# Two quantised feed-forward phases on one core: transposes moved from TensorE to the DMA crossbar, rounding split between two engines, down product reordered

## What was changed

The diff passes `crossbar=True` to both feed-forward phases. The transposes of xq and hq are then transfers that SyncE issues from SBUF to SBUF, all on one queue, hq in two parts; their copies out of PSUM by ScalarE go away, and xqT has two buffers. Exceptions stay on TensorE: the first x tile, the last hq of d, and the transposes of yn. GpSimd rounds only the first half of hq, ScalarE the second. In d (`skew`) the down product of row n-2 runs between the two halves of row n's gate and up products, and x is normalised by ScalarE from row 2 on with a bias that GpSimd forms. In b VectorE's order is changed, and GpSimd takes the moments of y before it rounds x.

```diff
@@ -713,18 +713,22 @@
     t = Tensors(nc, stack, phase)
     if biased:
         HELD.pop("softmax_attention")(t, lambda area, ident, up_free: ffn_program(
-            nc, d, t, width, biased, ternary, src, dst, w_scale, area, ident, up_free))
+            nc, d, t, width, biased, ternary, src, dst, w_scale, area, ident, up_free, crossbar=True))
         return
     area = {n: t.ps(f"ps{n}", [P, 1024]) for n in (3, 1, 2, 0)}
-    ffn = ffn_program(nc, d, t, width, biased, ternary, src, dst, w_scale, [area[i] for i in range(4)])
+    ffn = ffn_program(nc, d, t, width, biased, ternary, src, dst, w_scale, [area[i] for i in range(4)], crossbar=True)
     store_last = HELD.pop("linear_attention")(ffn)
     last_rows = t.sem("last_rows")
     HELD["ffn"] = t, ffn, lambda sp: store_last(sp, last_rows), last_rows
...
     consts = t.sb("consts", [P, 5])
     half, eps, magic, minus_magic, carrier = (consts[:, i:i + 1] for i in range(5))
-    x_ln, xn, xq_f = (t.sb(n, [P, D]) for n in ("x_ln", "xn", "xq_f"))
+    x_ln, xn = (t.sb(n, [P, D]) for n in ("x_ln", "xn"))
+    xq_f = xn if crossbar else t.sb("xq_f", [P, D])
     xq = t.sb("xq", [P, D], BF16)
-    xqT = t.sb("xqT", [P, KC, P], BF16)
+    xqTs = [t.sb(f"xqT{i}", [P, KC, P], BF16) for i in range(1 + crossbar)]
+    nbias = t.sb("nbias", [P, 1]) if skew else None
     stats_moments = t.sb("stats", [P, 8])
...
@@ -780,7 +787,12 @@
 
 
     y_T = area[2][:, D:2 * D]
-    y_ps = y_T if biased else area[1][:, 0:D]
+    y_ps = area[3][:, D:2 * D] if skew else y_T if biased else area[1][:, 0:D]
+    LO = H2 // P
+    def xqT_of(n):
+        return xqTs[n % 2 if crossbar else 0]
 
...
+                tile(n, n)
+            return
+        if crossbar:
+            for n in range(B_LOOP_END):
                 tile(n, n)
             return
         for n in range(3):
...
+        def load_x(n):
+            sp.wait_ge(ln["xn"], n)
+            sp.dma_start(x_ln[:, :], x_t[n]).then_inc(loaded["x"], 16)
+        def turn_x(n):
+            sp.wait_ge(ln["xq"], n + 1)
+            if n > 1:
+                sp.wait_ge(full["up"], 2 * (n - 1))
+            sp.dma_start_transpose(xqT_of(n)[:, :, :], xq[:, :]).then_inc(turned["x"], 16)
+        def turn_hq(n):
+            if n > 0:
+                sp.wait_ge(full["y"], n)
+            sp.wait_ge(hs["hq"], n + 1)
+            sp.dma_start_transpose(hqT[:, 0:LO, :], hq[:, 0:LO * P]).then_inc(turned["lo"], 16)
+            sp.wait_ge(hs["hq1"], n + 1)
+            sp.dma_start_transpose(hqT[:, LO:HC, :], hq[:, LO * P:width]).then_inc(turned["hi"], 16)
+        def crossbar_tile(n, k):
+            front, mid, late, _, prep = parts(k)
+            if n == 0:
+                load_x(2)
+            if late:
+                sp.wait_ge(done["ynT"], n - 1)
+                sp.dma_start(d["xnT"][n - 2], ynT[:, :, :]).then_inc(storedT, 16)
+            row = n - 2 if skew else n - 1
+            if 0 <= row < NT:
+                sp.wait_ge(done["y"], row + 1)
+                sp.dma_start(out_t[row], y[:, :]).then_inc(stored, 16)
+            if n == 0 or row >= 0:
+                if row + 1 < NT:
+                    sp.dma_start(x_res[:, :], x_t[max(row + 1, 0)]).then_inc(loaded["res"], 16)
+            if skew and n == NT:
+                sp.wait_ge(done["y"], NT)
+                sp.dma_start(out_t[NT - 1], y[:, :]).then_inc(stored, 16)
+            if n == 0:
+                turn_x(1)
+            if n + 3 < NT:
+                load_x(n + 3)
+            if front and not (skew and n == NT - 1):
+                turn_hq(n)
+            if prep:
+                turn_x(n + 2)
         def tile(n, k):
             front, mid, late, _, prep = parts(k)
+            if crossbar:
+                return crossbar_tile(n, k)
             if prep:
                 sp.wait_ge(ln["xn"], n + 2)
...
+        def crossbar_front(n, k):
+            front, mid, late, _, _ = parts(k)
+            if front:
+                if n > 0:
+                    pe.wait_ge(turned["x"], 16 * n)
+                else:
+                    pe.wait_ge(done["xqT"], 1)
+                for half_no in range(2):
+                    for w, a, name in ((w_gate, 0, "gate"), (w_up, 1, "up")):
+                        if not biased and n == 0 and (half_no, a) != (1, 0):
+                            continue
+                        if n > 0:
+                            pe.wait_ge(done[name], 2 * n - 1 + half_no)
+                        if skew and n > 1 and (half_no, a) == (1, 1):
+                            pe.wait_ge(done["y"], n - 1)
+                        if not biased and n > 1 and (half_no, a) == (0, 1):
+                            pe.wait_ge(done["y"], n - 1)
+                        if not biased and n > 2 and (half_no, a) == (1, 0):
+                            pe.wait_ge(done["ynT"], n - 2)
+                        if half_no == 0 and n == 0:
+                            pe.wait_ge(loaded[name], 16)
+                        if a == 1 and n == 0 and up_free is not None:
+                            pe.wait_ge(up_free[0], up_free[1 + half_no])
+                        products(half_no, w, a, xqT_of(n)).then_inc(full[name], 1)
+                    if skew and half_no == 0 and n > 1:
+                        pe.wait_ge(done["up"], 2 * n)
...
+                        last_product(n - 2)
+            if late:
+                pe.wait_ge(lny["yn"], n - 1)
+                if front:
+                    pe.wait_ge(done["gate"], 2 * n + 2)
+                else:
+                    pe.wait_ge(done["ynT"], n - 2)
+                rows_T(n)
+        def last_product(row):
+            if row == 0:
+                pe.wait_ge(loaded["down"], 16)
+            if skew and row == NT - 1:
+                pe.wait_ge(done["hqT_lo"], 1)
+            else:
+                pe.wait_ge(turned["lo"], 16 * (row + 1))
+            for c in range(HC):
+                if c == LO:
+                    if skew and row == NT - 1:
+                        pe.wait_ge(done["hqT_hi"], 1)
+                    else:
+                        pe.wait_ge(turned["hi"], 16 * (row + 1))
+                mm = pe.matmul(y_ps, hqT[:, c, :], w_down[:, c, :], start=(c == 0), stop=(c == HC - 1))
+            mm.then_inc(full["y"], 1)
...
+            front, mid, _, _, _ = parts(k)
+            if mid and not skew:
+                if front:
+                    pe.wait_ge(done["up"], 2 * n + 1)
+                else:
+                    pe.wait_ge(done["y"], n - 1)
+                last_product(n - 1)
+            elif mid and not front:
+                pe.wait_ge(done["up"], 2 * n)
+                last_product(n - 2)
+                pe.wait_ge(hs["hq"], n)
+                hq_T(0, 8).then_inc(full["hqT_lo"], 1)
+                pe.wait_ge(hs["hq1"], n)
+                hq_T(8, HC).then_inc(full["hqT"], 1)
+                pe.wait_ge(done["y"], n - 1)
+                last_product(n - 1)
...
@@ -975,12 +1116,57 @@
             act.activation(xq_f[:, :], xn[:, :], ACT.Identity, bias=magic, scale=x_inv[:, :]).then_inc(ln["xq_f"], 1)
             if biased:
                 act.wait_ge(ln["xq_f"], n + 1)
-                if k > 0:
+                if k > 1 and crossbar:
+                    act.wait_ge(turned["x"], 16 * (n - 1))
+                elif k > 0:
                     act.wait_ge(full["xqT"], n)
                 act.activation(xq[:, :], xq_f[:, :], ACT.Identity, bias=minus_magic).then_inc(ln["xq"], 1)
...
+        def crossbar_tile(n, k, between):
+            front, mid, late, _, prep = parts(k)
+            if front:
+                if n > 0:
+                    act.wait_ge(hs["prod"] if biased else done["up"], 2 * n)
+                for half_no in range(2):
+                    if biased:
+                        act.wait_ge(done["gate"], 2 * n + half_no + 1)
+                        act.activation(hid(gate, half_no), hid(gate, half_no), ACT.Silu).then_inc(hs["silu"], 1)
+                    else:
+                        act.wait_ge(full["gate"], 2 * n + half_no + 1)
+                        act.wait_ge(ln["dq"], n + 1)
+                        act.activation(hid(gate, half_no), halves(area[2 * half_no]), ACT.Silu, scale=x_dq[:, 0:1]).then_inc(done["gate"], 1)
+                    if half_no == 0 and between is not None:
+                        between()
+            if late:
+                if n > 2:
+                    act.wait_ge(storedT, 16 * (n - 2))
+                act.wait_ge(full["ynT"], n - 1)
+                act.copy(flat(ynT), y_T).then_inc(done["ynT"], 1)
+            if skew and prep:
+                act.wait_ge(ln["nb"], n + 3)
+                act.wait_ge(ln["xq"], n + 2)
+                act.activation(xn[:, :], x_ln[:, :], ACT.Identity, bias=nbias[:, :], scale=rstd[:, :]).then_inc(ln["xn"], 1)
+            if front:
+                act.wait_ge(hs["inv"], n + 1)
+                for half_no in range(2):
```

(186 more changed lines are left out.)

## The program it belongs to

```python
def act_quant(x):
    scale = 127.0 / clip(max(abs(x), axis=-1, keepdims=True), 1e-5)
    return clip(round(x * scale), -128, 127) / scale
# layer 0, hidden width 1664, no biases; weights are ternary
gate = silu(bitlinear(x, w_gate)); up = bitlinear(x, w_up)
x = x + bitlinear(gate * up, w_down)
# layer 1, hidden width 2048, with biases
gate = silu(bit_linear(x, gate_w, gate_b)); val = bit_linear(x, val_w, val_b)
x = x + bit_linear(gate * val, out_w, out_b)
# bitlinear(x, w) = act_quant(x) @ weight_quant(w).T; the first x is layernorm(x)
```

## Baseline

| | us |
|---|---|
| median of 3 | 1754.28 (1751.76 to 1756.39) |
| profiled execution, its own time | 1753.26 |
| its span | 1751.5 |

### Profiler output for the unedited kernel

How to read it: one execution, slowest core, us unless ns; L and a number is a source line. 1 busy time by engine, 2 the same in 40 slices (tenths; PEclk the granted TensorE clock), 3 DMA queues, 4 the chain that set the end, 5 groups by cost and what they waited for, 6 DMA issues and landing times.

```text
span 1751.5 us, 29464 instructions
## 1 busy us (share of the span) xinstructions
PE 1670.3 (95%) x9988; PEld 1352.9 (77%) x9988; DVE 1283.5 (73%) x2805; ACT 1043.4 (60%) x2094; POOL 835.9 (48%) x870
## 2 busy tenths in 40 slices
PE   7999999899888999999999999999999999889997
PEld 6999999655456888988889888888888888744443
DVE  4333666488677687797878878778787777789996
ACT  4654555366566566675656656656576565556665
POOL 1111111255466546365453644635546354358886
PEclk9999999899998999999999999999999999899999
DMA  8754666522443211214212123131223311232121
GB/s 291 280 233 188 239 248 259 212 90 96 141 135 137 85 61 53 92 49 152 66 61 84 49 86 133 49 97 48 74 71 121 97 48 64 87 132 73 55 73 43
DMA packets 94082, 203.67 MB, mean 116 GB/s; under 512 B 8336, under 2 KB 42128, under 8 KB 89616
## 3 DMA queue, kind: packets, MB, share of 16 engines
q1 hardware_dynamic: 93968, 202.22, 33.0%
HBM read 157.23 MB, written 44.96 MB: 115 GB/s over the span
## 4 chain that ended last, share of the span: by engine, by line
PE 52%; DVE 7%; POOL 6%; issue 3%; ACT 1%; DVEq 0%; POOLq 0%
PE c_A L65 17%; PE c_D L65 8%; PE c_C L65 5%; PE c_B L65 5%; PE c_B L1468 3%; POOL d_h L1067 2%; PE c_C L1468 2%; PE c_C L1459 2%; PE c_D L1459 2%; PE d_ps L882 2%; PE c_A L1459 2%; PE c_B L1459 1%; DVE d_up L1136 1%; POOL d_x_res L1074 1%; DVE d_gate L1133 1%
## 5 line engine op out<-in xcount | busy, mean ns | idle before, releaser
L1635 ACT ACTIVATE c_probs<-c_probs,c_n_bias,c_q_scale 128x384 f32<-128x384 f32 (+1 forms) x256 | 192.5, 754 | 173.8 <-DVE c_n_bias L1903 172.0
L1774 POOL TENSOR_TENSOR c_k_sse<-c_k_ss,c_consts 128x2 f32<-128x2 f32 x64 | 12.5, 195 | 444.1 <-DVE c_k_ss L1858 444.0
L1914 DVE TENSOR_SCALAR c_probs<-c_probs,c_p_inv 128x384 f32<-128x384 f32 (+1 forms) x256 | 104.7, 452 | 4.6
L65 PE MATMUL c_D<-c_wq_hi,c_xnT_hi 128*128 128x512 f32 x256 | 105.8, 413 | 0.0
L65 PE MATMUL c_D<-c_wq_hi,c_xnT_lo 128*128 128x512 f32 x256 | 100.5, 392 | 0.0
L65 PE MATMUL c_D<-c_wq_lo,c_xnT_hi 128*128 128x512 f32 x256 | 99.8, 390 | 0.0
L1854 DVE TENSOR_TENSOR c_oT_lo<-c_A,c_oT_hi 128x512 fp32r<-128x512 f32 x64 | 44.2, 691 | 73.6 <-ACT c_oT_hi L1649 73.4
L65 PE MATMUL c_A<-c_probsT_hi,c_v_hi 128*128 128x512 f32 x224 | 89.5, 399 | 0.0
L65 PE MATMUL c_A<-c_probsT_lo,c_v_hi 128*128 128x512 f32 x224 | 89.0, 397 | 0.0
L65 PE MATMUL c_A<-c_probsT_hi,c_v_lo 128*128 128x512 f32 x224 | 88.9, 397 | 0.0
L1762 POOL TENSOR_TENSOR c_q_rows<-c_q_a,c_q_b 128x512 f32<-128x512 f32 x64 | 82.9, 1295 | 6.9 <-POOL c_q_b L1758 3.8
(11 more groups left out here) (301 smaller groups left out, 5866.9 us busy)
## 6 DMA issues: line engine op xcount, KB each, us to landing
a_ffn_raw<-in_ffn_w SPq DMA_DIRECT2D x8, 3072.0 KB, 17.2
a_ffn_raw<-in_ffn_w SPq DMA_DIRECT2D x8, 2496.0 KB, 10.7
c_raw_xn<-xnT SPq DMA_DIRECT2D x64, 256.0 KB, 3.3
c_raw_ctx<-in_ctxT SPq DMA_DIRECT2D x32, 512.0 KB, 4.8
c_x_res<-xw SPq DMA_DIRECT2D x32, 512.0 KB, 3.7
xw<-c_y SPq DMA_DIRECT2D x32, 512.0 KB, 3.2
ffn_ternary<-a_ffn_out SPq DMA_DIRECT2D x4, 1536.0 KB, 15.2
ffn_ternary<-a_ffn_out SPq DMA_DIRECT2D x4, 1248.0 KB, 8.1
```

Of the source, the lines that this page charges most:

```text
L65: mm = pe.matmul(out, a, b, start=(k == 0), stop=(k == n - 1))
L1635: ins = act.activation(probs[:, u, j, 0:kb * P], probs[:, u, j, 0:kb * P], ACT.Exp, bias=n_bias[:, u, j:j + 1], scale=q_scale[:, u // 2, h ...
L1914: ins = dve.tensor_scalar(row, row, p_inv[:, u, j:j + 1], None, ALU.mult)
```

## Forecast, written ahead of the run

Biased rows were taken as bound by a new ring of products and transposing transfers, 11.8 us (8 us saved), unbiased rows as 10.0 us (8 us saved): 1754 - 16 = 1738 us, range 1718 to 1782 us.

## On the chip

New time over old: 1.0086, so slower.

The changed kernel takes 1770.25 us (1768.36 to 1771.24, 4 runs) against 1755.34 us before (1751.76 to 1757.45, 4 runs): ratio 1.0086, 95% interval 1.0071 to 1.0101. It is slower by 15 us. One execution of the kernel with phase d put back (6955 us) and one of the kernel with the order alone (4240 us) were disturbed and are left out of all that follows. Three marks in each trace say where; c's first query product and d's first gate product bound phase c.

What follows compares the result with a forecast made beforehand.

Steps and rivals of the forecast that it cites:

- 8 us of gain were forecast: Unbiased phase: a row falls from 10.60 to 10.0 us, 8 us less over 14 rows.
- VectorE waits 0.79 us per row for TensorE, which loses transposes: Unbiased phase: the step behind the fall of a row from 10.60 to 10.0 us.
- the transfers would be met in time: Unbiased phase: transposes have about 4.4 us before they delay the down product, which they just meet.
- 8 us were forecast: Biased phase: a row takes 11.8 us instead of 12.33, and 15 rows save 8 us.
- the ring shrinks by about 2 us to 10.3 us: Biased phase: the GpSimd ring (hq roundings, d_h product, maximum, scale, ScalarE's multiplication) shortens as ScalarE rounds half of hq.
- 11.8 were forecast: Biased phase: row time in us, from the new ring of products and transposing transfers; 12.33 us before.
- The ring that the prediction did name: Biased phase: hq transposes await a down product, x's follow, next first products wait; products 2 x 3.5 us plus transfers 4.8.
- 4.8 were assumed: Biased phase: us for 640 KB of transposing transfers per row, assumed to go like plain ones.
- the strongest way to the other side: Transposing transfers take 8 us per row: biased ring 15 us, unbiased row 11.5, kernel near 1805; slower overall had chance 0.30.

## Review

### Why the prediction was wrong

It forecast 1738 us, faster by 16; the kernel takes 1770 us, slower by 15.

**What the change costs and where.** By the traces 5.9 us are lost up to the end of the unbiased phase and 11.2 us in the biased one. The main cause that runs show is the changed order of work in the unbiased phase, not the transfers. Putting y and its moments ahead of the next x scale lengthens a row there from 10.60 to 11.88 us on the kernel before, with no crossbar transpose in it, and the whole kernel by 5 to 6 us (ratio 1.0035). With that phase's transposes on the DMA the order costs more. Two kernels that have them, the biased phase as before, and differ in nothing but that order (the x scale, the first maximum of h and GpSimd's rounding of x) stand at ratios of 0.9993 with the old order and 1.0090 with the changed one, 17 us apart. With the old order the row is 10.69 us and phase c's queries begin 11.9 us earlier than before; in the changed kernel they begin 5.9 us later. So the order costs 17.8 us there and eats a gain of 11.9. Putting back the x scale and GpSimd's rounding in the changed kernel, and leaving the maximum, brought 8.7 of these in its trace, at a row of 11.41 us, but the total did not fall (ratio 1.0090, runs from 1764.03 to 1774.63 us). The changed kernel with the whole order put back was not run.

The biased phase takes 221.0 instead of 209.8 us in the traces. What it is worth in total is not shown: with it alone put back the kernel still stood at a ratio of 1.0090. By its trace 7.4 us of that are three long rows, which kernels with the unbiased phase's transposes on the DMA and the biased phase as before have, and neither the kernel before nor the changed one; why they are long is open.

**The unbiased phase: 8 us of gain were forecast.** The step that failed is "VectorE waits 0.79 us per row for TensorE, which loses transposes". That wait was taken as free time. By the trace it belongs to a ring: y must be read out of PSUM before the next up product may write the same area, that product feeds VectorE's product, maxima and scales, and y comes last. The ring holds no transpose, and with the transposes gone and the order as before the row was still 10.69 us. The new order of VectorE wasn't priced at all. It makes x's scale, ScalarE's quantisation and its SiLU one line, and VectorE then waits 1.78 us per row for the SiLU. That the transfers would be met in time was right: in the changed kernel's rows from 357 to 460 us TensorE never waits for one.

**The biased phase: 8 us were forecast.** The step "the ring shrinks by about 2 us to 10.3 us" failed. The 2 us of rounding that GpSimd loses come back on ScalarE as 1.15 us, ahead of its two passes over x and the SiLU for which GpSimd's products wait: 6.24 us from the scale of h to the first of these products, 4.70 us of products and 1.69 us of maximum and scale are 12.63 us, where 11.8 were forecast and 12.32 measured before. Cutting that rounding to 0.32 us brought the shortest rows to 12.09 us, where by the trace the up product's wait for y comes next. The ring that the prediction did name, down product, both transposes, gate and up products, was sized nearly right for its transfers: from the first issue for hq at 1668.10 to the product that waits for x at 1673.39 are 5.3 us, and 4.8 were assumed. It closes within 12.6 us too, but that first issue came 0.07 us after GpSimd's rounding had ended, and with x's transfer issued first TensorE's wait fell from 2.0 to 1.2 us and the row stayed at 12.62. So the strongest way to the other side, transfers of 8 us, did not come about either.

**Also not priced.** The steady row accounts for 4.7 of the biased phase's 11.2 us. The rest lies mostly in four rows of 13.2 to 14.4 us, three of them just behind a row with a granted clock of 0.76 or 0.86 and one of these the last; this is read from the trace and wasn't tried. From the last row's first gate product to the end, the phase takes 31.5 us instead of 26.7: down products of two rows behind now stand between and behind the last row's halves, and the gate product itself took 3.31 instead of 1.90 us at a lower clock. TensorE's clock was granted at 0.99 of full speed in the biased phase before and 0.96 after, and at 0.99 and 0.91 in the middle of the unbiased one. In the changed kernel (stretch us, length, busy of PE, PEld, DVE, ACT, POOL, clock, DMA share, GB/s):

```profile
400.00:404.00 4.00, 4.00 (x16) 1.64 (x14) 2.98 (x10) 1.77 (x2) 1.35 (x3) 0.72 0.18 66
...
1620.00:1624.00 4.00, 3.11 (x8) 1.18 (x9) 3.14 (x6) 0.00 (x0) 3.82 (x6) 0.60 0.49 135
```

Both stretches follow one in which TensorE idled (2.2 us before 1620.9 for x), and each holds a part at the lower level of 1.2 GHz: from 400 to 402 us and from 1621 to 1624 us the granted clock was 0.50. Eight products of 512 columns took 3.51 instead of 1.89 us in the second, and that row of d is 13.71 us.

### What to carry to other kernels

When work leaves the busiest engine, follow each ring again through the engine that receives it: with a rounding of 1.15 us put ahead of a SiLU on ScalarE and 2 us freed on GpSimd, the row went from 12.32 to 12.63 us. A wait that the profile shows on an engine is free time only if nothing in its ring depends on that engine's own earlier work; a shared PSUM area makes such a ring without any visible link in the mathematics. Change the order and the place of work in separate steps: here the new place gained 11.9 us in a phase and the new order lost 17.8 us in it.

### What the hardware showed

A transposing transfer from SBUF to SBUF of half of d's hq (256 KB) landed in 3.3 us and one of x (128 KB) in 2.5 us, at the median:

```profile
d_hqT<-d_hq SPq DMA_TRANSPOSE x30, 3.3
...
d_xqT<-d_xq SPq DMA_TRANSPOSE x15, 2.5
```

The Trainium skill, page Advanced Engine Details and Errata, section X-Bar Transpose (TRN2), puts transposing DMAs at the speed of regular ones. By landing this trace agrees in part only: plain transfers of 256 KB landed in 2.3 to 2.8 us in the same phase and in 3.4 us in phase c, against 3.3 us for a transposing one of that size and 2.5 us for one of half of it. And each transposing transfer held SyncE's queue for 1.2 to 1.4 us, where plain issues in the same rows held it 0.33 to 0.58 us, and the packets under 512 bytes rose from 8,336 to 83,985 over the whole kernel and the DMA engines' busy share in d from 0.19 to 0.46.

VectorE's normalisation of 128x512 took 0.54 us, and 2.19 us when it met a rounding on GpSimd. The Trainium skill, page SBUF — State Buffer, section Who interferes with whom, says that some VectorE instructions and GpSimd's share a port pair that one holds for its whole instruction; the trace agrees, as the short instruction ended within 0.3 us of the half of the rounding in progress. In one row of the kernel with the biased phase put back, y came 0.37 us late, two short instructions thus fell behind the rounding, and the row took 17.63 instead of 12.32 us.
